# Opening a cross-attention layer inside the last group of the layer before it

### What does this kernel compute?

```python
x = _layernorm(x + _L0_attn_ref(x, wq, wk, wv, wo, proj, w1, b1, w2, b2, g1, beta1, g2, beta2))
x = _layernorm(x + _L0_xattn_ref(x, ctx_1024, norm_w, norm_b, ctx_norm_w, ctx_norm_b, Wq, Wkv, Wo, mask))
x = _layernorm(x + _L0_ffn_ref(x, Wr, br, W1, b1, W2, b2))

def _L0_xattn_ref(x, context, ..., Wq, Wkv, Wo, context_mask):   # 16 heads of 64
    xn, cn = layer_norm(x, norm_w, norm_b), layer_norm(context, ctx_norm_w, ctx_norm_b)
    q, (k, v) = heads(xn @ Wq), split(heads(cn @ Wkv))
    sim = where(mask, einsum('bhid,bhjd->bhij', q * 64 ** -0.5, k), neg)
    return rows(einsum('bhij,bhjd->bhid', softmax(sim), v)) @ Wo
```

### What does the change do?

Tiles of both layers now lie in one shared piece of on-chip memory (`arena`), so that cross attention's tiles may be written while layer one still runs. In the last group of layer one, where other groups make projections of the next, the kernel loads and splits cross attention's q, k and v weights (in quarters, at steps of the attention), normalises and turns the first two contexts, and makes ten of the first batch's 16 pieces between the group's products; the other six follow its last product. The output's weight is loaded alone when layer two starts. The last group's closing statistics are taken as its sums are made. The normalised probabilities overwrite their source instead of a tile of their own, and the exponential waits for the transposes of four heads before. The expert layer's weights take their place in the shared memory too.

```diff
+QK_AT = 6 * WCOLS // 2
+V_AT = QK_AT + 2 * KI * GT
+EXP_AT = V_AT + G4 * H * (DH + 1)
+CTX_AT = EXP_AT + 2 * GT
+ARENA = CTX_AT + 4776
...
+    w = {n: v.take(P, [WCOLS], F16) for n in ("q_hi", "k_hi", "v_hi", "q_lo", "k_lo", "v_lo")}
+    v.skip_to(QK_AT)
+    k2 = [v.take(P, [KI, S2 + 1], F16) for _ in range(2)]
+    q2 = [v.take(P, [KI, T], F16) for _ in range(2)]
+    xt = [v.take(P, [2, KD, T], F16) for _ in range(2)]
+    xt32 = v.take(P, [KD, T], F32)
+    xn = v.take(T, [D], F32)
+    s_neg = v.take(T, [2, S2], F32)
+    p_at = v.at
+    p32 = v.take(T, [4, S2], F32)
+    xn_next = arena[0:T, p_at:p_at + D]
+    xt32_next = arena[:, p_at + D:p_at + D + KD * T].rearrange("p (k t) -> p k t", k=KD)
+    v.skip_to(V_AT)
+    v2 = [v.take(JP, [JT, INNER], F16) for _ in range(2)]
+    xr = v.take(P, [2, 2 * KD * T], F32)
+    v.skip_to(EXP_AT)
+    xc = v.take(JP, [JT, D], F32)
+    v.skip_to(CTX_AT)
+    ctx = v.take(JP, [2, JT, D], F32)
+    cn32 = v.take(P, [KD, S2], F32)
+    cn = [v.take(P, [2, KD, S2 + 1], F16) for _ in range(2)]
+    mask8 = v.take(T, [2, S2 + 1], U8)
+    mask_bias = v.take(T, [2, S2], F32)
+    stats, mom = v.take(P, [JT + 1, 6], F32), v.take(P, [JT + 1, 2], F32)
+    rstd, shift = v.take(P, [JT + 1], F32), v.take(P, [JT + 1], F32)
+    gx, bx, gc, bc = (v.take(P, [KD], F32) for _ in range(4))
+    v.skip_to(ARENA)
...
+        shared = Arena(arena)
+        hi = {n: shared.take(P, [WCOLS], F16) for n in names[0:3]}
+        lo = {n: shared.take(P, [WCOLS], F16) for n in names[0:3]}
+        hi.update({n: sb(f"a_{n}_hi", [P, WCOLS], F16) for n in names[3:]})
...
-        phi_exp = sb("phi_exp", [P, 2, GT], F32)
-        qt = sb("qt", [P, KI, GT], F32)
-        kt = sb("kt", [P, KI, GT], F32)
-        v1 = sb("v1", [P, G4, H, DH + 1], F32)
+        shared.skip_to(QK_AT)
+        qt, kt = shared.take(P, [KI, GT], F32), shared.take(P, [KI, GT], F32)
+        shared.skip_to(V_AT)
+        v1 = shared.take(P, [G4, H, DH + 1], F32)
+        shared.skip_to(EXP_AT)
+        phi_exp = shared.take(P, [2, GT], F32)
...
+        HEAD_PIECES = ([("v", i) for i in range(2 * JT)] + [("k", i) for i in range(KI)] + [("q", i) for i in range(2)])
+        HEAD = ([("C", n, k) for n in range(2) for k in range(KD)] + HEAD_PIECES[0:4] + [("X", n, k) for n in range(2) for k in range(KD)]
+                + HEAD_PIECES[4:])
+        head_bank = [s_ps[0], s_ps[1], o_ps[0], o_ps[1]]
+        HEAD_STATS_AT, HEAD_C_AT, HEAD_X_AT = (2, 14), (18, 22), (16, 21)
+        CHUNK, CHUNKS = WCOLS // 4, 4
+        SPLIT_STEPS = {"v": range(4, 8), "k": range(11, 15), "q": range(18, 22)}
...
+            sp.wait_ge(pb_ready, ready(use(NG - 2, "W", 0)))
+            for t, n in ((cross.g_x, "norm_w"), (cross.b_x, "norm_b"), (cross.g_c, "ctx_norm_w"), (cross.b_c, "ctx_norm_b")):
+                sp.dma_start(t, a[f"L0_xattn_{n}"].rearrange("(k p) -> p k", p=P), allow_slow_non_contiguous=True).then_inc(head_vec, 16)
+            for n in range(2):
+                sp.dma_start(cross.ctx[:, n, :, :], a["ctx_1024"][n, :, :].rearrange("(p t) d -> p t d", t=JT)).then_inc(prep.ctx_loaded[n], 16)
+                sp.dma_start(cross.mask8[:, n, 0:S2], a["mask_BxS2_bf1"][n, :].partition_broadcast(T)).then_inc(prep.mask_loaded[n], 16)
+            sp.wait_ge(pb_ready, ready(use(NG - 2, "Y", G4 - 1)))
+            for i, n in enumerate(head_weights):
+                at_least(sp, head_w_lo, CHUNKS * i)
+                sp.dma_start(late_stage.rearrange("p (k n) -> p k n", n=INNER), head_src[n]).then_inc(head_w_loaded, 16)
+            sp.wait_ge(prep.mask_loaded[1], 16)
...
+            def head_claim(i):
+                if i < 2:
+                    pe.wait_ge(s_copied, UNITS * NG)
+                elif i < 4:
+                    pe.wait_ge(o_done, UNITS * NG)
+                else:
+                    pe.wait_ge(head_free[i % 4], i // 4)
+                return head_bank[i % 4]
+            def head_turn_ctx(n):
+                pe.wait_ge(prep.xc_done, n + 1)
+                for k in range(KD):
+                    ps = head_claim(HEAD.index(("C", n, k)))
+                    for t in range(JT):
+                        mm = pe.transpose(ps[:, t * JP:(t + 1) * JP], cross.xc[:, t, k * P:(k + 1) * P], ident[0:JP, 0:JP])
+                    mm.then_inc(head_ready, 1)
+            def head_turn_x(n):
+                pe.wait_ge(prep.xn_done, n + 1)
+                for k in range(KD):
+                    ps = head_claim(HEAD.index(("X", n, k)))
+                    pe.transpose(ps[:, 0:T], (cross.xn, cross.xn_next)[n][:, k * P:(k + 1) * P], ident[0:T, 0:T]).then_inc(head_ready, 1)
+            def head_pieces(pieces):
+                cn_hi, cn_lo = cross.cn
+                xt_hi, xt_lo = cross.xt
+                for kind, j in pieces:
+                    if (kind, j) == ("v", 0):
+                        pe.wait_ge(prep.cn_done, KD)
+                    if j == 0:
+                        pe.wait_ge(head_w_lo, CHUNKS * (head_weights.index(kind) + 1))
+                    if (kind, j) == ("q", 0):
+                        pe.wait_ge(prep.xt_done, 1)
+                    ps = head_claim(HEAD.index((kind, j)))
+                    if kind == "q":
+                        for i in range(4):
+                            for k in range(KD):
+                                mm = split_product(pe, ps[:, i * T:(i + 1) * T], head_pair("q", k, (4 * j + i) * P, P),
+                                                   (xt_hi[:, 0, k, :], xt_lo[:, 0, k, :]), k == 0, k == KD - 1)
+                    elif kind == "k":
+                        for k in range(KD):
+                            mm = split_product(pe, ps[:, 0:S2], head_pair("k", k, j * P, P),
+                                               (cn_hi[:, 0, k, 0:S2], cn_lo[:, 0, k, 0:S2]), k == 0, k == KD - 1)
+                    else:
+                        t, half = divmod(j, 2)
+                        cols = slice(t * JP, (t + 1) * JP)
+                        for k in range(KD):
+                            mm = split_product(pe, ps[0:JP, :], (cn_hi[:, 0, k, cols], cn_lo[:, 0, k, cols]),
+                                               head_pair("v", k, half * 512, 512), k == 0, k == KD - 1)
+                    mm.then_inc(head_ready, 1)
...
+                    if is_last(g) and t in HEAD_C_AT:
+                        head_turn_ctx(HEAD_C_AT.index(t))
...
+                    head_pieces(HEAD_PIECES[0:4])
                 turn(g, 1)
                 if not is_last(g):
                     project_k(g + 1, range(K_EARLY, KI))
                     project_v(g + 1, range(V_EARLY))
...
+                    for n in range(2):
+                        head_turn_x(n)
+                    head_pieces(HEAD_PIECES[4:8])
...
+                    head_pieces(HEAD_PIECES[8:10])
...
+            head_pieces(HEAD_PIECES[10:])
...
+            def head_split_high(n, c):
+                i = head_weights.index(n)
+                act.wait_ge(head_w_loaded, 16 * (i + 1))
+                cols = slice(c * CHUNK, (c + 1) * CHUNK)
+                act.activation(cross.w[f"{n}_hi"][:, cols], late_stage[:, cols], ACT.Identity, scale=WSCALE).then_inc(head_w_hi, 1)
...
+            def head_high(pieces):
+                for kind, j in pieces:
+                    use = HEAD.index((kind, j))
+                    act.wait_ge(head_ready, use + 1)
+                    act.activation(head_piece_out(0, kind, j), head_piece_in(use, kind), ACT.Identity,
+                                   scale=head_scale(kind)).then_inc(prep.piece_hi, 1)
...
+                    if is_last(g) and t - 1 in HEAD_C_AT:
+                        if t - 1 == HEAD_C_AT[0]:
+                            act.wait_ge(head_vec, 4 * 16)
+                        head_columns("C", HEAD_C_AT.index(t - 1))
+                    if is_last(g):
+                        for n, steps in SPLIT_STEPS.items():
+                            if t in steps:
+                                head_split_high(n, steps.index(t))
...
+                    head_high(HEAD_PIECES[0:4])
                 ln_out(g, 1, g2, be2)
...
+                        head_columns("X", n)
+                    head_high(HEAD_PIECES[4:8])
...
+                    head_high(HEAD_PIECES[8:])
...
+            def head_split_low(n, c):
+                dve.wait_ge(head_w_hi, CHUNKS * head_weights.index(n) + c + 1)
+                cols = slice(c * CHUNK, (c + 1) * CHUNK)
+                dve.scalar_tensor_tensor(cross.w[f"{n}_lo"][:, cols], late_stage[:, cols], WSCALE, cross.w[f"{n}_hi"][:, cols], ALU.mult,
+                                         ALU.subtract).then_inc(head_w_lo, 1)
+            def head_low(pieces):
+                for kind, j in pieces:
+                    use = HEAD.index((kind, j))
+                    dve.wait_ge(prep.piece_hi, HEAD_PIECES.index((kind, j)) + 1)
```

(141 more changed lines are left out.)

247 lines of the change are left out of this document (144 added, 103 removed).

### What does the profiler show before the change?

How to read it: one execution, slowest core, us unless ns; L and a number is a source line. 1 busy time by engine, 2 the same in 40 slices (tenths; PEclk the granted TensorE clock), 3 DMA queues, 4 the chain that set the end, 5 groups by cost and what they waited for, 6 DMA issues and landing times. The chain is left out here.

```text
span 2326.5 us, 57836 instructions
## 1 busy us (share of the span) xinstructions
PE 2204.5 (95%) x20778; PEld 1646.4 (71%) x20778; DVE 1529.9 (66%) x4387; ACT 1386.3 (60%) x3169; POOL 763.1 (33%) x1335
## 2 busy tenths in 40 slices
PE   5999999999997599999999999999999999989997
PEld 3776876876875366777677777767777767768886
DVE  4555455555544477777777777777777777566657
ACT  4556456456452367676767676776767676644534
POOL 1121221221211345444444444444445454200003
PEclk8999999999999699999999999999999999879999
DMA  5100000000000300000000000000000000042202
GB/s 137 39 2 1 0 0 0 0 0 0 0 1 1 102 10 16 10 16 11 15 14 12 16 10 15 10 16 10 16 10 15 10 9 2 1 109 91 92 1 64
DMA packets 45732, 51.44 MB, mean 22 GB/s; under 512 B 19120, under 2 KB 37664, under 8 KB 45504
## 3 DMA queue, kind: packets, MB, share of 16 engines
q1 hardware_dynamic: 45504, 48.45, 7.1%
HBM read 44.78 MB, written 3.67 MB: 21 GB/s over the span
## 5 line engine op out<-in xcount | busy, mean ns | idle before, releaser
L1450 POOL TENSOR_SCALAR p_norm<-p,p_rec 112x375 f32<-112x375 f32 x512 | 304.3, 596 | 630.5 <-DVE p_rec L1301 540.9
L1305 DVE TENSOR_TENSOR pt_lo<-b_t,pt_hi 125x336 f16<-125x336 f32 x512 | 258.0, 504 | 164.4 <-ACT pt_hi L1180 163.2
L1287 DVE CUSTOM_DVE_ANT_0 s_neg<-b_s,mask_bias 112x375 f32<-112x375 f32 x512 | 274.8, 537 | 95.6 <-PE b_s L1021 88.9
L1180 ACT ACTIVATE pt_hi<-b_t 125x336 f16<-125x336 f32 x512 | 227.6, 445 | 138.1 <-PE b_t L1030 136.2
L1174 ACT ACTIVATE p<-s_neg,neg_max 112x375 f32<-112x375 f32 x512 | 307.9, 601 | 0.5 <-DVE neg_max L1287 0.5
L1030 PE MATMUL b_t<-ident,p_norm 112*125 112x112 f32 x1536 | 274.2, 288 | 9.0 <-POOL p_norm L1450 2.5
L1030 PEld LDWEIGHTS b_t<-ident,p_norm 112*125 112x125 f32 x1536 | 215.6, 190 | 49.7 <-POOL p_norm L1450 26.9
L662 POOL TENSOR_SCALAR_AFFINE_SELECT sm<-sm 112x448 f32<-112x448 f32 x128 | 71.7, 584 | 424.8 <-ACT sm L442 424.8
L1154 ACT ACTIVATE v_hi<-b_pb 125x512 f16<-125x512 f32 x192 | 114.8, 598 | 109.9 <-PE b_pb L64 109.8
L62 PE MATMUL b_pb<-cn_hi,b_wk_hi 128*128 128x375 f16 x512 | 166.4, 325 | 2.1 <-DVE b_wk_lo L1332 2.1
L64 PE MATMUL b_pb<-cn_hi,b_wk_lo 128*128 128x375 f16 x512 | 165.6, 323 | 0.0
(11 more groups left out here) (256 smaller groups left out, 6442.2 us busy)
## 6 DMA issues: line engine op xcount, KB each, us to landing
w_raw<-in_L_ffn_W_dram SPq DMA_DIRECT2D x16, 1024.0 KB, 7.5
ctx<-in_ctx_dram SPq DMA_DIRECT2D x32, 375.0 KB
out_dram<-c_z SPq DMA_DIRECT2D x8, 448.0 KB, 3.2
x_sb<-in_x_dram SPq DMA_DIRECT2D x1, 3136.0 KB, 19.1
ff<-in_L_attn_w_dram SPq DMA_DIRECT2D x2, 1024.0 KB, 6.4
y_t<-in_L_xattn_Wkv_dram SPq DMA_DIRECT2D x2, 1024.0 KB, 10.0
mask<-in_mask_BxS_bf_dram SPq DMA_DIRECT2D x32, 41.0 KB, 2.6
a_raw<-in_L_attn_wq_dram SPq DMA_DIRECT2D x1, 1024.0 KB, 5.0
```

The source lines that it names most:

```text
L1180: act.activation(pt_hi[:, h % 4, :], t_ps[h % 2][0:JP, 0:JT * T], ACT.Identity).then_inc(pt_hi_done, 1)
L1287: dve.tensor_tensor_reduce(s_neg[:, h % 2, :], s_ps[h % 2][0:T, 0:S2], mask_bias[:, par, :], -1.0, 3.4e38, ALU.add, ALU.min, neg_max[:, h ...
L1305: dve.tensor_tensor(pt_lo[:, h % 4, :], t_ps[h % 2][0:JP, 0:JT * T], pt_hi[:, h % 4, :], ALU.subtract).then_inc(pt_lo_done, 1)
L1450: pool.tensor_scalar(p_norm[:, h % 4, :], p32[:, h % 4, :], p_rec[:, h % 4:h % 4 + 1], 0.0, ALU.mult, ALU.add).then_inc(p_norm_done, 1)
```

### How fast was the old version?

| | |
|---|---|
| median of 3 runs | 2336.74 us (2332.95 to 2337.68) |
| the profiled execution | 2328.24 us, span 2326.5 us |
| TensorE busy | 2204.5 us, 95% of the span |
| VectorE, ScalarE, GpSimd busy | 1529.9, 1386.3, 763.1 us |

### What was predicted before the run?

TensorE was taken as the busiest engine, starved for 52.5 us between the layers. Gain 52.5 - 11 - 3 - 4 - 6 = 28.5 us, so 2336.7 - 28.5 = about 2308 us, range 2296 to 2319.

### What happened to the run time?

Change in run time: -1.5%.

The changed kernel takes 2297.57 us (2295.51 to 2309.25), the kernel before, beside it, 2336.66 us. The ratio, taken of the means, is 0.9846, 95% interval 0.9811 to 0.9881: faster by 28 to 44 us. The medians are 39.1 us apart. The profiled execution has a span of 2293.8 us against 2326.5, 32.7 us less.

The account below looks back on a forecast made before the run.

Parts of the forecast that it names:

- The tail behind the last product: Between the layers: six pieces left there cost at most 8 us, last eviction, subtraction and layer change 3 us, together 11 us.
- The weights' loads: Last group's attention: each of three loads awaits the last low half in one staging tile, 2 us each, 6 us lost.
- 9 us with the transposes: Last group: 6 us for loads, plus 3 us for twelve context transposes and four for x on a full TensorE.
- The pieces in the group's waits: Last group: ten pieces, 13 us at most, fill waits of 4.5 and 4.4 us, which leaves 4 us.
- The rival that didn't come: In-place normalising makes the exponential wait at 512 heads, 0.1 us each: 51 us more, 2359 us; chance of slower 0.04.

### Why was the prediction right, and which terms were too large?

**The main cause.** Between layer one's last sum and cross attention's first scores the kernel before had 52.5 us in which a serial chain ran: loads, weight splits, normalisation of two contexts, and only then sixteen projection pieces. TensorE was busy for 26.5 us of the 52.3. In the changed kernel 7.7 us are left of it, at the cost of 8.7 us more in the last group (8.3 us by the clock of the trace, 0.4 us of which it had gained before), and the first scores come 36.4 us earlier. The runs split this up by the first scores. The kernel before has them at 804.9 us. With weights and loads moved into the group, but the contexts' work and all pieces behind it, they come at 793.4 us (11.6 us gained). With the contexts' work moved too they come at 777.1 us (16.3 us more); idle products stood in the pieces' places in this run, and its last group's attention took as long as the changed kernel's. With ten pieces moved as well they come at 768.5 us (8.6 us more). The same kernel without the idle products had them at 780.4 us, 3.3 us later, nearly all of it in an attention at a lower clock (0.89 against 0.96); by that run the last two shares are 12.9 and 11.9 us. No part alone carries the gain: the weights and loads are worth some 12 us, the contexts' work 13 to 16 us, the ten pieces 9 to 12 us.

**Direction and mechanism: right.** The prediction had the opening's chain hidden in the last group and 28.5 us gained, 2308 us: of the 52.5 us, 11 us were to stay behind the last product and 13 us to come back as a longer last group. The traces have 7.7 and 8.7 us. Measured were 2297.57 us, ratio 0.9846 (0.9811 to 0.9881), 39 us less by the medians. In the profiled executions it is 32.7 us.

**The tail behind the last product: too large.** The prediction took 8 us for the six pieces left behind the last product and 3 us for what follows, 11 us. It was 7.7 us. All six were priced as value pieces at 1.29 us, though the rows that the prediction names hold no key or query piece. The trace of the changed kernel has key pieces 0.96 us apart and query pieces 1.18 us. And the final normalisation of x ran beside them instead of behind.

**The weights' loads: the step that failed.** The prediction charged 2 us for each of three loads that must await the last one's low half, 6 us. Only the value weight was awaited:

```profile
ACT arena L642 <- DMA ff<-in_L_xattn_Wkv_dram: 3.3, 1, 3.3
```

The key weight had landed before its quarters' turn; they start without a wait. And this wait wasn't worth its length. ScalarE works in order, so a wait for a load holds the scores' copies behind it (here they start at 687.8 us, right behind the quarter that waited until 687.3), but the trace shows TensorE standing only 0.8 us for such a copy. With the value weight's split put two steps later the wait was gone, and the last attention product came 0.9 us earlier; the last sum came 0.9 us later, mostly since the granted clock fell to 0.58 behind that product. So the loads cost about 1 us and not 6.

Still the attention part of the group (second scores to last product) grew by 5.9 us, where the prediction had 9 us with the transposes. The trace shows what fills it beside the load: one context's transposes (0.8 us), two waits for VectorE's rows (0.8 us), the wait ahead of the last product (1.4 us more than before), for halves that stand behind the weights' quarters on ScalarE and VectorE, and a granted clock of 0.72 from 690 to 696 us. The last is worth little: with idle products in the pieces' places and the clock at 1.00 there, the same part took 38.2 us, against 38.6 us. The prediction had no term for these but the transposes; that its 9 us lie near 5.9 is in part luck. By the Trainium skill, PSUM — Partial Sum Buffer, section "Engine vs sequencer instructions", ScalarE's, VectorE's and GpSimd's queues are strictly first in, first out; this trace agrees, with the copies at 687.8 us behind the wait of 3.3 us.

**The pieces in the group's waits: the number near, the reason not.** Predicted were 4 us of the ten pieces that don't fit into the waits of the last group; from the last attention product to the last sum it was 2.9 us. The prediction set the pieces' 13 us on TensorE against 8.9 us of waits. Fifty idle products, 11 us, in the same places cost nothing (37.5 us, against 37.8 us without them), and the ten pieces, six value and four key pieces, are 11.6 us by the distances above. What the trace shows in place of the overhang is a wait of 2.0 us, in which TensorE stands until ScalarE has cleared a bank, and a granted clock of 0.57 over the 4 us around its end.

**The rival that didn't come.** The prediction's strongest way to a slower kernel had the exponential wait for a transpose in each head, since the probabilities are now normalised in place. The batches keep their lead of 36.9 to 37.0 us over the first 30 of 32, and ScalarE's idle time ahead of the 512 exponentials is 1.4 us in all, against 0.5 us:

```profile
L1478 ACT ACTIVATE arena<-arena,neg_max 112x375 f32<-112x375 f32 x512 | 308.0, 602 | 1.4 <-DVE neg_max L1575 1.4
```

**Was it the clock?** In the kernel before, the granted clock was 0.71 between the layers, and 0.50 from 760 to 780 us, the lower of TensorE's two levels (1.2 against 2.4 GHz); TensorE had stood idle up to 767.8 us, for 15 us. This was tried as a rival: with idle products in these waits of the kernel before (77 in all), the clock there rose to 0.91, and the whole stretch between the layers still took 53.1 us. From 760 to 780 us the chain of loads, splits and statistics bounds it, not TensorE. The Trainium skill, TensorE: Matmul & The Clock Gate, section "HAM oscillation — how this bites in real kernels", tells of kernels that lose time because waits lower the clock. The trace agrees that it fell; by this run the fall from 760 to 780 us cost nothing. For the pieces behind it there is a bound: with twice as many idle products the clock was high throughout, and from the first key piece's copy to the last one's it took 17.6 us, against 22.9 us. So the clock has at most 5.2 us of the 36.4 there.

**What was left over.** 3.7 us of the 36.4 were lost again by the end of the profiled execution. The lead of the first 30 batches, 36.9 to 37.0 us, falls only in the last steps of cross attention, where the code is the same and the granted clock was 0.83 against 1.00 in a stretch of 20 us. It shows no cost of the change. The 39 us of the medians against 32.7 us in the traces lie within the spread: beside the experiments the kernel before had a median of 2331.55 us in 19 runs, 34 us above the changed kernel.

### What carries over to other kernels?

A layer's opening is a chain over all engines, and its price is the time from the last result of one layer to the first main product of the next, not the busy time in it; moved into the waits of the layer before it can be hidden almost whole (52.5 us to 7.7 us for 8.7 us), but only if loads, preparation and first products all go (11.6, 16.3 and 8.6 us here). Price what is moved by the engines that must copy and free its results, since idle TensorE products in the same places were free. When runs scatter by more than the effect, compare the position of a named instruction in the traces.

### What did the runs show of the hardware?

A lower granted clock is not only the mark of idle time. In the run with all pieces after the last product, TensorE was busy for all of these 22 us in the expert layer and had 0.50; the line of the 45 us before it is shown too:

```profile
2195.00:2240.00 45.00, 43.44 (x341) 35.84 (x339) 21.02 (x34) 17.00 (x25) 3.16 (x8) 0.93 0.00 1
2240.00:2262.00 22.00, 22.00 (x77) 16.68 (x75) 9.62 (x34) 6.83 (x15) 5.44 (x12) 0.50 0.08 22
```

The changed kernel had 1.00 in the same part of its program, and this execution's time (2313.55 us) is the highest of the four of its kernel (2296.67 to 2313.55). The kernel before with 154 idle products between its layers had such a stretch too, in layer one and long before the first of them: TensorE busy for all of the 10 us from 80 to 90 us, at 0.50, and its first sum came 9.8 us late. What brings such a stretch about wasn't tried. A float32 product of 128 by 128 by 128 took about 0.22 us here and is recorded as two instructions: 42 of them filled 9.5 us as 84 records.
